# A transformer block with routed experts on one core: MLP rows normed on ScalarE a pair ahead, deeper buffers, and part of the expert weighing moved to GpSimd

## The chip, the cores and the metric

One core of a Trainium2 chip runs the whole program. The metric is device time in microseconds (us) of one execution; less is better. The kernel is written in Bass: each engine (TensorE = PE, VectorE = DVE, ScalarE = ACT, GpSimd = POOL, SyncE = SP) has its own instruction stream in program order, and the streams meet only at semaphores, whose waits and increments stand in the code.

## The reference

The input x is (512, 32, 8, 8). Four steps follow each other, cut here to their core:

```python
def conv_block(v):                                       # on ln_c(x)
    h = ln(conv2x2(v)); h = h + attention(ln(h))         # 512 images x 16 tokens x 128
    return h + gelu(ln(h) @ w1 + b1) @ w2 + b2           # MLP 128 -> 512 -> 128
x  = x + conv_block(ln_c(x))
u  = ln_t(t);  p = softmax(u @ router_w)                 # t: x as rows of 32 channels
t  = t + sum over the top 2 of 8 experts: p_k / sum(p) * (u @ expert_w[k])
x  = x + blur5x5(ln_c(x))
t  = t + recurrence(batch_norm(ln_t(t) @ W.T), V)        # 64 steps with a sigmoid
```

## The kernel before, in words

The work is 16 quads (`QUADS`) of 128 partitions x 512 columns, held in SBUF for the whole run (`XA` input, `H2` rows). There are three phases with a barrier between them: `attention_phase` (to about 318 us), `rows_phase` (to about 794 us) and `recurrence_phase`. The change lies in `rows_phase` (L704) alone.

`rows_phase` takes the quads in 8 pairs and is a software pipeline written out by hand: every engine runs a loop of 19 iterations, and `stages(i)` (L760) says which pair each stage works on in iteration i. The stages before are `a` = i (MLP), `f` = i-1 (norm of the 32-channel rows, routing logits), `g` = i-2 (top-2 choice, gate weights), `m` = i-8 (eight experts), `n` = i-9 (rows plus experts, norm ahead of the blur), `b` = i-10 (blur), `c` = i-11 (last projection). So iterations 0 to 7 are the MLP stretch, 8 and 9 the joint, 10 to 15 the expert stretch, 16 to 18 the tail. The order of the calls in each engine's loop is the order of its queue.

The MLP stretch, iteration a. For a quad q, DVE takes statistics of the pair ahead (`stats_u`, L1214), the root (`rsqrt`, L89: eleven small dependent instructions, shared with the variance of stage f, so that `rsqrt_of` covers 40 columns), and writes the normed rows into `hn` (`norm_u`, L1231, four TENSOR_SCALAR on 128x128). PE turns them (`turn_u`, L773), ACT copies them out with gain and shift (`keep_uT`, L998), and then come eight steps per pair: `up` (L782, into banks 1 to 3), `gelu` on ACT (L990, into `mid`), `down` (L791, into banks 4 and 5). DVE adds the result to the rows (`add_mlp`, L1241). In the same iteration stage f runs `total_e`, POOL `center_e`, ACT `square`, DVE `variance_e`, the root, POOL `scale_e`, PE `turn_e` (L802), ACT `keep_xT`, PE `route` (L814); stage g runs `choose_first`, `choose_second`, ACT `half_tanh`, DVE `weights`, POOL `split` (L1149), PE `turn_parts` (L824), ACT `keep_parts`. Before, the DVE order is: add_mlp(2f+1), total_e, stats_u(a+1), choose_first, variance_e, root, norm_u(2a+2), choose_second, add_mlp(2a), weights, norm_u(2a+3). On PE, `turn_u(2a+2)` comes after four steps, `turn_parts` before step 6, `turn_e` before step 7, `route` after step 7.

The expert stretch, iteration m. For each expert e, PE spreads the gate weights over the rows (`gate`, L835, banks 4 and 5, one per quad of the pair), DVE multiplies each bank with the input rows into a buffer of two halves (`weigh`, L1318), and PE multiplies by the expert's matrix and sums all eight in banks 0 to 3 (`share`, L846). ACT copies the sum out (`keep_m`), PE turns it (`turn_m`, L864), DVE adds it to the rows in `x2a` (`add_experts`, L1329), and the blur of the pair before (`blur_rows`, L879) reads `x2a` too, so `add_experts(p)` waits for `blurred` of p-1. The norms around the blur go through DVE `total`, POOL `center`, ACT `square`, DVE `variance`, ACT `guess`, DVE `rstd`, POOL `scale`.

## Time and profile before

| what | value |
|---|---|
| median of 3 runs | 871.33 us (869.22 to 872.4) |
| profiled execution, its own time | 864.82 us |
| its span, first to last instruction | 863.0 us |
| busy PE / DVE / ACT / POOL, share of the span | 71% / 66% / 36% / 28% |
| mean granted TensorE clock | 0.855 of full |

How to read the rows. A timeline row gives start, length, engine, line, operation, what it writes and reads, how many instructions are merged, and in brackets how long the engine stood idle before and which instruction released it. A row of the windows view gives the stretch, its length, the busy time of PE, PE's weight loads, DVE, ACT and POOL (instructions in parentheses), then the granted TensorE clock (1.00 is 2.4 GHz, 0.50 is 1.2 GHz), the share of the DMA engines and GB/s. A row of the lines view gives the group and its count, the busy time, the mean ns of one, and the idle time ahead.

### The profile page before, as it was taken

Reading aid. Unit: us, or ns where it says so; the run is one execution under the profiler, and the core shown is the slowest. Engines: PE = TensorE matmul, PEld = TensorE weight load, DVE = VectorE, ACT = ScalarE, POOL = GpSimd, SP = SyncE. Lnnn points to the kernel's source line nnn. Section 1 sums busy time; section 2 is a strip of 40 time slices with the busy share of each in tenths; the row PEclk is TensorE's granted clock in tenths of the full one; section 3 lists DMA queues with packets and bytes.
Section 4 is the critical chain, followed back from the end, with each engine's and each line's share of the span. In section 5 each row is a group of like instructions: output and inputs, shape, how many; then the busy total and the mean of one; then the engine's idle time right before and its main releaser. Section 6 shows DMA issues by size and latency. Waiting matters only on the chain. (4 is left out here: it accounts for less than half of the span.)

```text
span 863.0 us, 16397 instructions
## 1 busy us (share of the span) xinstructions
PE 609.1 (71%) x6325; PEld 425.5 (49%) x6365; DVE 567.5 (66%) x1655; ACT 307.4 (36%) x673; POOL 238.1 (28%) x237
## 2 busy tenths in 40 slices
PE   3377696866957755796787677674667677665998
PEld 3265574654746543564565556331333343342786
DVE  3787877888688347656876666756777767741343
ACT  2143252542434322332343333112223433444455
POOL 0323223232232302323434435202233323331000
PEclk9696997988889586989999989666899989986998
DMA  6200000000000010000000000000000000000111
GB/s 230 99 2 1 1 0 0 0 0 0 0 0 2 1 38 1 0 1 1 0 1 1 1 0 1 2 1 2 2 2 2 3 2 2 2 2 0 50 74 74
DMA packets 2799, 12.91 MB, mean 15 GB/s; under 512 B 305, under 2 KB 561, under 8 KB 2097
## 3 DMA queue, kind: packets, MB, share of 16 engines
q1 hardware_dynamic: 2736, 12.06, 3.7%
q8 instruction: 42, 0.69, 0.3%
q14 instruction: 21, 0.16, 0.1%
HBM read 7.86 MB, written 4.19 MB: 14 GB/s over the span
## 5 line engine op out<-in xcount | busy, mean ns | idle before, releaser
L1326 DVE TENSOR_TENSOR f_mid<-banks,XA 128x512 f32<-128x512 f32 x128 | 82.1, 683 | 28.6 <-remote 22.7
L798 PEld LDWEIGHTS banks<-pack,f_mid 128*128 128x128 f32 x512 | 73.0, 206 | 33.9 <-issue 33.4
L238 PE MATMUL banks<-pack,a_xc 128*128 128x128 f32 x128 | 27.1, 363 | 77.7 <-DVE a_xc L541 64.6
L788 PE MATMUL banks<-f_hnT,pack 128*128 128x512 f32 x128 | 74.6, 670 | 0.9 <-ACT f_hnT L1002 0.9
L843 PE MATMUL banks<-f_pT,select 128*128 128x512 bf16 x89 | 38.4, 457 | 49.4 <-DVE f_mid L1326 44.1
L798 PE MATMUL banks<-pack,f_mid 128*128 128x128 f32 x512 | 72.6, 289 | 0.0
L995 ACT ACTIVATE f_mid<-banks,pack 128x512 f32<-128x512 f32 x64 | 43.8, 687 | 75.2 <-PE banks L788 74.1
L238 PEld LDWEIGHTS banks<-pack,a_xc 128*128 128x128 f32 x128 | 19.4, 184 | 82.4 <-DVE a_xc L541 69.4
L860 PE MATMUL banks<-f_mid,pack 32*32 32x256 f32 x2048 | 52.7, 445 | 6.6 <-DVE f_mid L1326 5.8
L1244 DVE TENSOR_TENSOR H<-banks,f_res 128x512 f32<-128x512 f32 x16 | 11.0, 687 | 63.6 <-PE banks L798 63.6
L843 PEld LDWEIGHTS banks<-f_pT,select 128*128 128x128 bf16 x128 | 10.1, 102 | 80.8 <-DVE f_mid L1326 67.7
L1550 DVE TENSOR_TENSOR H<-XA,Y 128x128 f32<-128x128 f32 x64 | 23.8, 373 | 37.5 <-ACT Y L1517 37.5
L410 ACT ACTIVATE a_xnT<-banks,pack 128x256 f32<-128x256 f32 x32 | 16.3, 560 | 86.6 <-PE banks L238 86.6
L1517 ACT ACTIVATE Y<-banks,r_bias 128x64 f32<-128x64 f32 x128 | 33.3, 310 | 26.9 <-PE banks L1500 26.1
L1492 PE MATMUL banks<-XN3T,r_wxsT 128*128 128x128 f32 (+1 forms) x124 | 40.1, 413 | 0.0
L1500 PE MATMUL banks<-Y,pack 128*128 128x64 f32 x256 | 39.4, 277 | 0.8 <-ACT Y L1517 0.7
L1500 PEld LDWEIGHTS banks<-Y,pack 128*128 128x128 f32 x256 | 34.0, 193 | 10.9 <-ACT Y L1517 10.2
L1123 POOL TENSOR_TENSOR f_xe<-H,f_emean 128x512 f32<-128x512 f32 x16 | 16.4, 1048 | 75.7 <-DVE f_emean L1252 75.7
L779 PE MATMUL banks<-pack,f_hn 128*128 128x128 f32 x64 | 12.8, 335 | 32.9 <-DVE f_hn L1237 32.9
L493 POOL TENSOR_TENSOR a_hr<-a_hv,a_half 128x8 f32<-128x8 f32 x8 | 13.1, 1636 | 77.5 <-DVE a_hv L164 77.5
L1237 DVE TENSOR_SCALAR f_hn<-H,f_mv,f_rs 128x128 f32<-128x128 f32 x64 | 32.9, 575 | 0.3
L255 PE MATMUL banks<-a_xnT,pack 128*128 128x256 f32 x128 | 32.9, 411 | 0.0
(227 smaller groups left out, 1470.4 us busy)
## 6 DMA issues: line engine op xcount, KB each, us to landing
XA<-in_x SPq DMA_DIRECT2D x4, 1024.0 KB, 4.9
out<-H SPq DMA_DIRECT2D x7, 512.0 KB, 2.6
pack<-in_pack SPq DMA_DIRECT2D x1, 1547.5 KB, 6.5
pack<-in_pack SPq DMA_DIRECT2D x1, 626.0 KB, 5.0
pack<-in_pack SPq DMA_DIRECT2D x1, 579.0 KB, 3.8
f_select<-in_select SPq DMA_DIRECT2D x1, 512.0 KB, 4.2
out<-H SPq DMA_DIRECT2D x1, 384.0 KB, 2.3
f_dist<-in_dist SPq DMA_DIRECT2D x1, 256.0 KB, 2.8
```

The lines of the kernel that those rows point to most:

```text
L238: mm = pe.transpose(dst[:, t * P:t * P + P], src[:, t * P:t * P + P], ident)
L255: mm = pe.matmul(dst[:, :, :, odd], w["pew"][:, (2 * odd + dy) * D:(2 * odd + dy + 1) * D], src[:, :, dy, :], start=(dy == 0), stop=(dy == 1))
L788: pe.matmul(bank(1 + g % 3), w["w1"][:, k * P:k * P + P], half(hnT, q % 2), start=True, stop=True)\
L798: mm = pe.matmul(bank(4 + q % 2)[:, t * D:t * D + D], mid[:, at:at + P], w["w2"][:, k * D:k * D + D], start=(k == 0 and t == 0), stop=(k = ...
L843: pe.matmul(bank(4 + l), select[:, e * P:e * P + P], pT[:, p * N2 + l * W:p * N2 + l * W + W], start=True, stop=True).then_inc(s[f"spread{ ...
L860: mm = pe.matmul(bank(j)[32 * t:32 * t + 32, 0:256], w["mix"][r, e * C:e * C + C], src, start=(e == 0), stop=(e == E - 1), skip_group_chec ...
L995: act.activation(mid[:, (g % 4) * W:(g % 4) * W + W], bank(1 + g % 3), ACT.Gelu, bias=w["b1"][:, k:k + 1]).then_inc(s["gelu_done"], 1)
L1237: last = dve.tensor_scalar(hn[:, k * D:k * D + D], H2[:, q * W + t * D:q * W + t * D + D], mv[:, 2 * k:2 * k + 1], rs[:, k:k + 1], ALU.sub ...
L1326: dve.tensor_tensor(yb[:, at:at + W], bank(4 + l), XA[:, p * N2 + l * W:p * N2 + l * W + W], ALU.mult)\
L1492: pe.matmul(slots(h, n, count), wxsT[:, :], steps(XN3T)[:, n // PPT, n % PPT:n % PPT + count, h * 32:h * 32 + 32, :], start=(n % GR == 0), ...
L1500: pe.matmul(slots(h, n, 1), w["vT"][:, :], Y[:, (n - 1) % YS, h * HALF:h * HALF + HALF], start=False, stop=True, skip_group_check=True).th ...
L1517: act.activation(Y[:, n % YS, h * HALF:h * HALF + HALF], slots(h, n, 1), ACT.Sigmoid, bias=bias[:, 0:1]).then_inc(s[f"y_done{h}"], 1)
```

## The change

In the MLP stretch: `norm_u` goes from DVE to ACT (Identity with scale = root and bias = -mean x root; the bias is one new DVE instruction, `shift`); statistics and root run one pair further ahead (`stats_u(i + 2)`), so `rs` has two slots; `choose_first` goes ahead of the statistics; on PE `turn_e` goes ahead of step 6, `route` between the up and the down of step 7, and `turn_parts` to step 1 of the next iteration, with a stage `h` = i-3 of its own (`keep_parts` too). In the expert stretch: the weighed buffer has three slots instead of two, the rows buffer `x2a` two instead of one, so `add_experts` waits for the blur of two pairs before; for experts 3 and 6 the second quad is copied from bank 5 by ACT (`lift`) and multiplied by POOL (`weigh_lifted`); calls on PE, DVE and POOL are reordered, on POOL `split` behind `center_b` and `center_r`.

```diff
+LIFTED = (3, 6)
-        mT, x2a, xb, yb = hn, hnT, res, mid
+        mT, xb = hn, res
+        ring, rows2 = (mid[:, 0:N2], mid[:, N2:2 * N2], sqe[:, :]), (hnT[:, :], xe[:, :])
+        up1 = sb("up1", W)
...
@@ PE loop
-                            if k == 6 and g is not None:
-                                turn_parts(g)
-                            if k == 7 and f is not None:
+                            if k == 1 and h is not None:
+                                turn_parts(h)
+                            if k == 6 and f is not None:
                                 turn_e(f)
                             if 8 * a + k + 2 < STEPS:
                                 up(8 * a + k + 2)
+                            if k == 7 and f is not None:
+                                route(f)
                             down(8 * a + k)
-                        if f is not None:
-                            route(f)
...
+                    if m is not None:
+                        gate(m, 1)
                     if b is not None:
                         blur_rows(b, min(b + 2, PAIR))
                     if m is not None:
-                        gate(m, 1)
+                        gate(m, 2)
...
@@ ACT
+                def norm_u(q):
+                    p = q // 2
+                    act.wait_ge(s["u_shift"], p + 1)
+                    if q >= 2:
+                        act.wait_ge(s["u_turned"], q - 1)
+                    for t in range(T):
...
+                        last = act.activation(hn[:, k * D:k * D + D], H2[...], ACT.Identity,
+                                              scale=rs[:, at:at + 1], bias=shift[...])
+                    last.then_inc(s["u_normed"], 1)
...
+                def lift(p, e):
...
+                    act.activation(up1[:, :], bank(5), ACT.Copy).then_inc(s["lift"], 1)
...
+                norm_u(0)
                 load_table(act, "gelu")
+                norm_u(1)
                 keep_uT(0)
...
+                            if k == 0 and a + 1 < PAIR:
+                                norm_u(2 * a + 2)
...
                             if k == 4 and a + 1 < PAIR:
+                                norm_u(2 * a + 3)
...
                     if c is not None:
                         keep_stats(c)
+                    if m is not None:
+                        lift(m, 6)
@@ POOL
+                def weigh_lifted(p, e):
...
+                    pool.tensor_tensor(half(ring[k % 3], 1), up1[:, :], XA[...], ALU.mult).then_inc(s["pooled"], 1)
...
-                    if g is not None:
-                        split(g)
...
                     if b is not None:
                         center_r(b)
+                    if m is not None:
+                        weigh_lifted(m, 3)
+                    if g is not None:
+                        split(g)
                     if n is not None:
                         scale("b", xb, n)
+                    if m is not None:
+                        weigh_lifted(m, 6)
@@ DVE
-                    for l in range(2):
+                    for l in range(1 if e in LIFTED else 2):
...
-                    if p:
-                        dve.wait_ge(s["blurred"], p)
+                    if p >= 2:
+                        dve.wait_ge(s["blurred"], p - 1)
...
-                    if ahead:
-                        stats_u(a + 1)
                     if g is not None:
                         choose_first(g)
+                    ahead = i + 2 < PAIR
+                    if ahead:
+                        stats_u(i + 2)
+                    if n is not None:
+                        add_experts(n)
+                    if m is not None:
+                        weigh(m, 1)
...
-                    if ahead:
-                        norm_u(2 * a + 2)
...
-                    if ahead:
-                        norm_u(2 * a + 3)
```

## Rows read from the trace of the kernel before

**Rows 1.** Windows view, core 0: MLP iteration 1, 2 to 6, 7, then the joint.
```profile
353.96:379.51 25.55, 18.78 (x95) 13.50 (x93) 14.88 (x42) 8.11 (x12) 8.73 (x8) 0.80 0.00 1
379.51:519.62 140.11, 103.02 (x600) 77.53 (x600) 99.32 (x291) 49.71 (x71) 54.56 (x60) 0.93 0.00 1
519.62:542.46 22.84, 17.94 (x112) 14.70 (x112) 13.88 (x33) 8.59 (x12) 11.41 (x12) 0.93 0.00 1
542.46:573.72 31.26, 19.70 (x316) 9.43 (x322) 21.18 (x48) 3.40 (x6) 6.23 (x8) 0.67 0.00 1
573.72:603.15 29.43, 15.31 (x285) 5.97 (x288) 20.29 (x41) 5.07 (x7) 6.19 (x8) 0.65 0.01 1
...
628.53:753.17 124.64, 89.64 (x1795) 44.33 (x1818) 91.95 (x160) 46.28 (x91) 41.07 (x40) 0.92 0.01 2
753.17:794.60 41.43, 22.69 (x188) 13.30 (x188) 12.58 (x23) 19.32 (x42) 12.31 (x13) 0.78 0.00 1
```

**Rows 2.** Timeline of DVE and POOL in MLP iteration 2, one row of 7.
```profile
379.51 0.69 DVE L1244 TENSOR_TENSOR H<-banks,f_res 128x512 f32<-128x512 f32 x1 [10.08 <-PE banks L798]
...
384.98 0.41 DVE L1274 TENSOR_REDUCE f_m<-banks 128x32 f32<-128x256 f32 x1
...
387.32 1.21 DVE L1256 TENSOR_REDUCE f_es<-f_sqe 128x32 f32<-128x1024 f32 x1
...
390.92 0.20 DVE L108 SCALAR_TENSOR_TENSOR f_rs<-f_tmp_p,f_rs 128x40 f32<-128x40 f32 x1
391.15 2.69 DVE L1237 TENSOR_SCALAR f_hn<-H,f_mv,f_rs 128x128 f32<-128x128 f32 x4
391.20 2.05 POOL L1131 TENSOR_TENSOR f_xe<-f_xe,f_rs 128x512 f32<-128x512 f32 x2 [4.99 <-DVE f_rs L108]
...
523.24 0.95 DVE L1278 SCALAR_TENSOR_TENSOR f_wt<-f_d,pack 128x256 f32<-128x256 f32 x1
```

**Rows 3.** Timeline of PE, and of ACT's gelu, in the MLP stretch.
```profile
343.80 0.69 ACT L995 ACTIVATE f_mid<-banks,pack 128x512 f32<-128x512 f32 x1 [1.06 <-PE banks L788]
...
376.61 1.04 PE L811 MATMUL banks<-pack,f_xe 128*128 128x128 f32 x8
...
380.20 1.97 PE L820 MATMUL banks<-pack,XA 128*128 128x32 f32 x16 [0.80 <-ACT XA L1014]
...
393.99 0.66 PE L779 MATMUL banks<-pack,f_hn 128*128 128x128 f32 x4 [4.34 <-DVE f_hn L1237]
...
401.28 0.62 PE L832 MATMUL banks<-ident,f_parts 128*128 128x128 bf16 x8 [1.50 <-POOL f_parts L1158]
```

**Rows 4.** Windows view, single microseconds after PE's two idle spells of iteration 2.
```profile
395.00:396.00 1.00, 1.00 (x2) 0.34 (x1) 0.93 (x3) 0.46 (x1) 0.00 (x0) 0.50 0.00 0
...
402.00:403.00 1.00, 1.00 (x6) 0.54 (x5) 0.00 (x0) 0.15 (x1) 0.92 (x2) 1.00 0.00 0
```

**Rows 5.** Lines view, whole span: the nearest relatives of what is added.
```profile
L1326 DVE TENSOR_TENSOR f_mid<-banks,XA 128x512 f32<-128x512 f32 x128 | 82.1, 683 | 28.6 <-remote 22.7 <-PE banks L843 5.2
...
L1138 POOL TENSOR_TENSOR f_res<-H,XA 128x512 f32<-128x512 f32 x16 | 20.4, 1277 | 0.0
L441 ACT ACTIVATE a_kblk<-a_kT,pack 128x128 f32<-128x128 f32 x64 | 19.5, 395 | 0.0
...
L457 ACT ACTIVATE a_sq<-banks 128x512 f32<-128x512 f32 x16 | 8.8, 595 | 5.6 <-PE banks L341 5.6
...
L426 ACT ACTIVATE a_xsT<-banks,pack 128x128 f32<-128x128 f32 x16 | 6.9, 454 | 2.7 <-PE banks L285 2.7
...
L116 ACT ACT_TABLE_LOAD x4 | 5.1, 1283 | 2.0 <-PEq L67 1.3 <-PEq L1658 0.7
```

**Rows 6.** Timeline of DVE in the joint (iteration 9) and the expert stretch (iteration 12).
```profile
593.78 1.22 DVE L1352 TENSOR_REDUCE f_b_s<-f_sqb 128x32 f32<-128x1024 f32 x1 [5.54 <-ACT f_sqb L1008]
...
658.29 1.29 DVE L1335 TENSOR_TENSOR f_hnT<-banks,H 128x512 f32<-128x512 f32 x2 [3.39 <-PE banks L895]
...
662.20 1.01 DVE L1347 TENSOR_SCALAR f_r_mean<-f_r_s 128x32 f32<-128x32 f32 x1
```

More of the change, by code:

```diff
@@ L701, with lifted @@
 STEPS = QUADS * (MLP // P)
+LIFTED = (3, 6)
+def lifted(k):
+    return len(LIFTED) * (k // E) + sum(e < k % E for e in LIFTED)
 def rows_phase(core, w, d, blur, select, ident16, banks, XA, H2, XN3T, stats):
@@ L725, in rows_phase @@
         NV = 2 * T + G2
-        var, rs, tmp_p, tmp_t = (sb(n, NV) for n in ("var", "rs", "tmp_p", "tmp_t"))
+        var, tmp_p, tmp_t = (sb(n, NV) for n in ("var", "tmp_p", "tmp_t"))
+        rs, shift = sb("rs", 2 * NV), sb("shift", 4 * T)
         es1, emean = sb("es1", G2), sb("emean", G2)
@@ L840, in gate @@
                         pe.wait_ge(s["parts_kept"], p + 1)
+                    k = E * p + e
                     for l in range(2):
-                        pe.wait_ge(s[f"weighed{l}"], E * p + e)
+                        if l and k and (k - 1) % E in LIFTED:
+                            pe.wait_ge(s["lift"], lifted(k))
+                        else:
+                            pe.wait_ge(s[f"weighed{l}"], k - lifted(k) if l else k)
                         pe.matmul(bank(4 + l), select[:, e * P:e * P + P], pT[:, p * N2 + l * W:p * N2 + l * W + W],
@@ L960, in _ @@
                         share(m, 0)
-                        gate(m, 2)
                         share(m, 1)
                         gate(m, 3)
+                        share(m, 2)
                     if b is not None:
@@ L966, in _ @@
                     if m is not None:
-                        share(m, 2)
                         gate(m, 4)
@@ L970, in _ @@
                         gate(m, 5)
-                    if a is None and g is not None:
-                        turn_parts(g)
+                        share(m, 4)
+                    if a is None and h is not None:
+                        turn_parts(h)
                     if a is None and f is not None:
@@ L977, in _ @@
                     if m is not None:
-                        share(m, 4)
                         gate(m, 6)
@@ L996, in gelu @@
                                    bias=w["b1"][:, k:k + 1]).then_inc(s["gelu_done"], 1)
+                def norm_u(q):
[4 more added lines that the diff above has]
+                    for t in range(T):
+                        k = (q % 2) * T + t
+                        at = (p % 2) * NV + k
+                        last = act.activation(hn[:, k * D:k * D + D], H2[:, q * W + t * D:q * W + t * D + D], ACT.Identity,
+                                              scale=rs[:, at:at + 1], bias=shift[:, (p % 2) * 2 * T + k:(p % 2) * 2 * T + k + 1])
+                    last.then_inc(s["u_normed"], 1)
                 def keep_uT(q):
@@ L1158, in split @@
                     pool.tensor_tensor(part(2), tiles_in(rest), part(1), ALU.subtract).then_inc(s["parts"], 1)
+                def weigh_lifted(p, e):
+                    k = E * p + e
+                    pool.wait_ge(s["lift"], lifted(k + 1))
+                    if k >= 3:
+                        pool.wait_ge(s["shared"], k - 2)
+                    pool.tensor_tensor(half(ring[k % 3], 1), up1[:, :], XA[:, p * N2 + W:p * N2 + N2], ALU.mult)\
+                        .then_inc(s["pooled"], 1)
                 def center_b(p):
@@ L1226, in stats_u, with root @@
                                       1e-5, None, ALU.add).then_inc(s["u_var"], 1)
-                def rsqrt_of(lo, hi, n):
-                    rsqrt(dve, rs[:, lo:hi], var[:, lo:hi], tmp_p[:, lo:hi], tmp_t[:, lo:hi], s["rsq"], n)
-                def norm_u(q):
-                    dve.wait_ge(s["rsq"], RSQRT_STEPS * (q // 2 + 1))
-                    if q >= 2:
-                        dve.wait_ge(s["u_turned"], q - 1)
-                    for t in range(T):
-                        k = (q % 2) * T + t
-                        last = dve.tensor_scalar(hn[:, k * D:k * D + D], H2[:, q * W + t * D:q * W + t * D + D],
-                                                 mv[:, 2 * k:2 * k + 1], rs[:, k:k + 1], ALU.subtract, ALU.mult)
-                    last.then_inc(s["u_normed"], 1)
+                def root(lo, hi, n):
+                    at = (n % 2) * NV
+                    if n >= 2 and lo == 0:
+                        dve.wait_ge(s["u_normed"], 2 * n - 2)
+                    if n >= 5:
+                        dve.wait_ge(s["e_normed"], 2 * (n - 4))
+                    rsqrt(dve, rs[:, at + lo:at + hi], var[:, lo:hi], tmp_p[:, lo:hi], tmp_t[:, lo:hi], s["rsq"], n)
+                    if lo == 0:
+                        dve.wait_ge(s["rsq"], RSQRT_STEPS * (n + 1))
+                        at2 = (n % 2) * 2 * T
+                        dve.scalar_tensor_tensor(out=shift[:, at2:at2 + 2 * T], in0=mv[:, :].rearrange("p (t k) -> p t k", k=2)[:, :, 0],
+                                                 scalar=-1.0, in1=rs[:, at:at + 2 * T], op0=ALU.mult, op1=ALU.mult)\
+                           .then_inc(s["u_shift"], 1)
                 def add_mlp(q):
@@ L1400, in _ @@
                     if ahead or f is not None:
-                        lo, hi = 0 if ahead else 2 * T, NV if f is not None else 2 * T
                         if ahead:
-                            dve.wait_ge(s["u_var"], a + 2)
-                        rsqrt_of(lo, hi, i + 1)
+                            dve.wait_ge(s["u_var"], i + 3)
+                        root(0 if ahead else 2 * T, NV if f is not None else 2 * T, i + 2)
                     if n is not None:
-                        add_experts(n)
-                        total("b", x2a[:, :], n)
+                        total("b", rows2[n % 2], n)
+                    if m is not None:
+                        weigh(m, 2)
                     if b is not None:
```

111 lines of the change are left out of this document (60 added, 51 removed).

## The prediction

> **What bounds the kernel now.** I read the windows view first, because every engine is busy less than three quarters of the span and an average says nothing of a stage. Cut at iteration ends, it shows in the MLP stretch 140.11 us for five iterations, 28.02 each, with PE busy 103.02 (20.6 each), DVE 99.32 (19.9), ACT 9.9 and POOL 10.9 each [rows 1]: none is full, so a chain sets the pace. The timelines show which. In full flow PE needs 0.69 + 1.06 = 1.75 us for an up and a down, seen in the pitch of gelu, so 14.0 for the eight steps; with two turns at 0.66, turn_e 1.04, route 1.97 and turn_parts 0.62 a pair costs 18.9 at most [rows 3]. The other 9 us are waits and what follows them. PE stands 4.34 us for the normed rows, 0.80 for the kept rows ahead of route and 1.50 for the parts [rows 3]. After the long one the granted clock is 0.50, half speed; after the 1.50 it is 1.00 [rows 4]. The normed rows are late because DVE makes them at the end of its list: from add_mlp at 379.51 it goes through totals and statistics to choose_first at 384.98, variance at 387.32, the end of the root at 391.12, and only then the rows, at 2.69 us for four because POOL scales at the same moment (391.20) [rows 2].
>
> In the expert stretch five iterations take 124.64 us, 24.93 each, with PE busy 17.9 and DVE 18.4 [rows 1]. DVE's idle time has one large piece: 3.39 us ahead of add_experts, which waits for the blur of the pair before to leave the only rows buffer [rows 6]. In the joint the largest is 5.54 us, where the variance waits for a square whose rows POOL centres only after split, by the order of its queue [rows 6].
>
> **MLP stretch, part by part.** The eight norm instructions per pair leave DVE. On ACT one is between 395 ns (scale from memory, rows in SBUF) and 454 ns (scale and bias from memory) [rows 5]; it has both, so I take 454: 1.8 us a quad, 3.6 a pair. ACT then is busy 13.5 of about 20 us; that hides it, and if ACT were late, up and down would wait for gelu. The new shift instruction and its wait, some 0.4 us, come after the root and delay only choose_second. Running the statistics a pair ahead means that turn_u finds its rows ready: the 4.34 us wait goes, and the slow clock behind it. turn_parts works on parts made an iteration earlier, and route has an up between itself and the copy: those waits go too.
>
> What is late next is turn_e, moved from after step 6 to ahead of it. The chain runs add_mlp, totals, choose_first, statistics, variance, root: the same instructions as before in another order, so the root ends 391.12 - 379.51 = 11.6 us after add_mlp, and POOL's scaling of 2.05 ends at 13.75 [rows 2]. choose_first now runs while POOL centres, and one of its instructions then took 0.95 us; the same in another iteration adds up to 0.9: 14.6 [rows 2]. PE reaches turn_e after 0.66 + 10.5 + 0.66 + 0.62 = 12.4 and waits 2.2 us. Behind it come turn_e 1.04, two up-down steps 3.5 and route 1.97, together 21.1; call the iteration 21.2. The wait lies between the 1.50 that kept the clock and the 4.34 that lost it, nearer the first, so I take the full clock. At half clock four microseconds of work would cost some 2 us more in each of five iterations: 10 in all, the upper bound. If there is no wait at all, an iteration is PE's 18.9: 11.5 less in all, the lower bound.
>
> Sums: iterations 2 to 6 give 140.1 - 106.0 = 34.1. Iteration 1 has no choice and no parts: its root is early enough, so PE's own 18.9 - 0.6 = 18.3 stands against 25.55: 7.3. Iteration 7 has no statistics ahead, lacks two ups (half of 1.75 each) and a turn: 18.9 - 1.75 - 0.66 = 16.5 against 22.84: 6.3. At the start a price: ACT's table load of 1.28, hidden now, and a second quad's norm of 1.8 stand ahead of the first copy [rows 5]: -3.0. **MLP: 44.7 us gained.**
>
> **Expert stretch.** The second rows buffer takes away the 3.39. Two of sixteen multiplications leave DVE: 2 x 0.64 (0.683 less the overlap of two in a row) = 1.3 [rows 5]. That makes 24.93 - 4.7 = 20.2. In their place stand a copy on ACT, nearest row 595 ns, and a multiplication on POOL, 1277 for two full SBUF operands [rows 5], so a lifted quad takes 1.9 us in two queues instead of 0.68 in one. The third slot in the ring lets DVE go on to the next expert meanwhile. For expert 3 cover exists: turn_x2 stands on PE. For expert 6 the lift is queued on ACT behind keep_stats, four activations, and behind the lift stand guess and with it DVE's rstd and the last weigh. I walked the queues with these lengths and find the last share some 0.5 us late, and take 0.5 more for small DVE instructions that meet POOL, as one of 0.18 us took 1.01 in the row [rows 6]: 21.2. Gain in iterations 11 to 15 is 5 x 3.7 = 18.6, in 10 the same 3.7. The Trainium skill, GPSIMD Engine Reference, Engine selection, says that elementwise work on a tile belongs on VectorE, with GpSimd about 2x slower for two inputs. The rows give 1277 against 683, 1.9x [rows 5]; by the page a lifted quad would be 0.1 us dearer, 1.6 in all, an estimate from that page.
>
> In the joint, centring ahead of split takes the 5.54 away in iteration 9; about 0.6 comes back behind the lift: 4.9. Iteration 8 (31.26) keeps its long run of choice, variance and root on DVE; parts and turn_e find their inputs ready: 3.8, the least sure term, between 0 and 6. The tail has the same wait for the blur once: 3.0. **Expert stretch, joint and tail: 34.0 us gained.**
>
> **The sum.** 44.7 + 34.0 = 78.7. The durations come from an execution of 864.82 us (863.0 span and 1.8 around it), so 786.1 for such a one. The median of the runs shown is 871.33, 6.5 above it; carried over unchanged that gives 792.6, and I say 792.
>
> **Rivals.** *The lift takes the place of the blur wait.* If expert 6 holds the last share back by as much as the blur held DVE, iterations 10 to 15 stay near 24.9: 792 + 22.3 = 814. For it: two more in-order queues, POOL then scaling the r rows behind it. Against: both have 15 us idle per iteration [rows 1]. Here POOL's added work also meets DVE's small instructions; each such meeting cost 0.8 us [rows 6]. The Trainium skill, SBUF — State Buffer, Who interferes with whom, says a DVE instruction with two SBUF inputs and a GpSimd one that reads SBUF exclude each other; the stretched rows agree (0.95 and 1.01 us).
>
> *The root's chain stays the pace of the MLP stretch.* If contention and the half clock lengthen it, iterations come to 24.6: 792 + 17 = 809. For: turn_e really does wait. Against: the chain has been timed whole. *Both:* 831.
>
> *Slower:* ACT becomes the bound of the MLP stretch, its norms ahead of gelu in the queue. To undo 78.7 us over seven iterations each would have to be 21.2 + 11.2 = 32.4 us, so ACT's eight norms 22.5, 2.8 us each. That is six times the row; from there on it is slower, at 3 us each about 881. *No effect:* if the norm still waits for a root in its own iteration, the 28 us stay and the rest is lost in the lift: 870.
>
> **Chances.** Forecast 0.58 (own range 773 to 804); lift 0.15; root's chain 0.15; both 0.07; slower 0.03; no effect 0.02. The range 773 to 819 leaves out "both", the last two and the ends. Low end: PE's own pace in the MLP stretch (11.5) and 8 more where contention and the lift cost nothing. Some 0.5% is what a measurement of this kernel can tell from no change; faster 0.95, same 0.02, slower 0.03.
>
> **What would show it.** Right: PE's wait ahead of turn_u gone, 1 to 3 us ahead of turn_e in its place, MLP iterations near 21 with the clock close to 1.00, ACT's norm at 0.4 to 0.46; expert iterations near 21 with add_experts released by turn_m. Wrong: a granted clock of 0.50 behind turn_e, gelu late, gate 7 or share 6 waiting over 2 us for the lift or for POOL, joint iterations as long as before.

## The result, and the profile after

The changed kernel takes 806.59 us in the median of four runs (795.36 to 806.9), against 870.28 of the kernel before in the same comparison: a ratio of 0.9235, 95% interval 0.9152 to 0.9317. The profiled execution took 795.36 us (span 793.6, granted clock .864), 69.5 less than the 864.82 that the prediction summed against. Runs of one and the same kernel differ by some 10 us in the attention phase ahead of all this: MLP iteration 1 begins at 353.62 in this profile and at 363.01 in a repeat of the same kernel, and from there on the stages of the two agree. So experiments are compared below by stage times, cut where the prediction cut them. Ratios leave out runs more than 1.5% above the fastest of the same kernel, which for late_from2 below are the three longer of its six.

Windows view after: start and end, length, busy time of PE, PE's weight loads, DVE, ACT and POOL (instructions), granted clock; MLP iteration 1, 2 to 6, 7, joint 8 and 9, then 11 to 15.

```profile
353.62:372.27 18.65, 18.16 (x114) 13.65 (x113) 9.57 (x35) 11.75 (x20) 8.75 (x8) 1.00 0.00 1
372.27:469.79 97.52, 92.83 (x595) 70.26 (x593) 83.09 (x238) 63.48 (x109) 56.84 (x58) 1.00 0.00 1
469.79:487.72 17.93, 16.46 (x111) 12.81 (x109) 14.08 (x33) 7.91 (x11) 12.05 (x13) 1.00 0.00 1
487.72:516.99 29.27, 19.19 (x306) 7.43 (x306) 21.23 (x46) 4.31 (x7) 10.20 (x13) 0.65 0.01 2
516.99:544.19 27.20, 16.02 (x289) 6.55 (x288) 20.37 (x39) 6.05 (x9) 8.71 (x10) 0.79 0.01 2
566.96:685.20 118.24, 97.11 (x1820) 47.80 (x1818) 87.29 (x150) 50.96 (x100) 53.74 (x50) 0.87 0.01 2
```

Against [rows 1], PE fills nearly all of the MLP stretch now: iterations 2 to 6 take 19.50 each with PE busy 18.6 of them, at the full clock. The expert stretch has lost only 6.4 us in five iterations, and its PE is *busier* than before (97.1 against 89.6) at a lower clock (.87 against .92). The stage sums:

| stretch | gain forecast, us | gain measured, us |
|---|---|---|
| up to the end of the first odd add_mlp | -3.0 | 0.3 |
| MLP iteration 1 | 7.3 | 6.9 |
| MLP iterations 2 to 6 | 34.1 | 42.6 |
| MLP iteration 7 | 6.3 | 4.9 |
| iteration 8 | 3.8 | 2.0 |
| iteration 9 | 4.9 | 2.2 |
| iteration 10 | 3.7 | 2.6 |
| iterations 11 to 15 | 18.6 | 6.4 |
| tail, up to the next phase | 3.0 | 0.0 |
| last phase | 0 | 1.4 |
| sum | 78.7 | 69.4 |

**MLP.** Timeline of PE, DVE and POOL in iteration 4, which began at 411.35 (in brackets: idle time before, and what ended it).

```profile
415.40 0.70 DVE L1350 TENSOR_TENSOR f_sel<-f_wt,f_wm 128x256 f32<-128x256 f32 x1
...
418.37 0.17 DVE L1290 TENSOR_SCALAR f_var<-f_mv 128x8 f32<-128x8 f32 x1
...
419.02 0.60 PE L788 MATMUL banks<-pack,f_hn 128*128 128x128 f32 x4
...
422.05 0.20 DVE L108 SCALAR_TENSOR_TENSOR f_rs<-f_tmp_p,f_rs 128x40 f32<-128x40 f32 x1
...
422.33 2.23 POOL L1182 TENSOR_TENSOR f_xe<-f_xe,f_rs 128x512 f32<-128x512 f32 x2 [3.92 <-DVE f_rs L108]
...
423.53 0.63 PE L823 MATMUL banks<-pack,f_xe 128*128 128x128 f32 x4 [0.41 <-POOL f_xe L1182]
424.62 0.66 PE L823 MATMUL banks<-pack,f_xe 128*128 128x128 f32 x4 [0.47 <-POOL f_xe L1182]
...
427.83 1.97 PE L830 MATMUL banks<-pack,XA 128*128 128x32 f32 x16
```

turn_u (L788) and route (L830) wait for nothing; where 4.34 us stood [rows 3] there is no wait. The only wait left is the two pieces ahead of turn_e (L823), 0.88 us in all, and the clock stays at 1.00 behind it. An iteration is 19.54, so PE's own work in it is 18.66. That the chain to turn_e sets the pace, and not PE, shows in iteration 2, where turn_parts has nothing to turn yet:

```profile
384.45 0.63 PE L823 MATMUL banks<-pack,f_xe 128*128 128x128 f32 x4 [0.90 <-POOL f_xe L1182]
```

PE has half a microsecond less to do there, waits that much longer (0.90 and 0.47) and takes the same 19.54.

**End of an expert iteration.** Timeline of all engines in iteration 13, and the windows view of two stretches of it (the 1.00 and 0.50 behind the busy times are the granted clock).

```profile
632.26 0.22 ACT L1097 ACTIVATION_READ_ACCUMULATOR f_scratch<-banks 128x1 f32 x1
632.36 0.61 ACT L1088 ACTIVATE f_up<-banks 128x512 f32<-128x512 f32 x1
...
633.02 0.39 PE L859 MATMUL banks<-f_pT,select 128*128 128x512 bf16 x1 [0.68 <-ACT f_up L1088]
633.05 1.27 POOL L1216 TENSOR_TENSOR f_mid<-f_up,XA 128x512 f32<-128x512 f32 x1 [3.49 <-ACT f_up L1088]
...
633.38 0.99 DVE L692 TENSOR_TENSOR f_r_a<-f_r_guess,f_r_nv 128x32 f32<-128x32 f32 x1 [1.49 <-ACT f_r_guess L1064]
...
634.46 0.73 PE L879 MATMUL banks<-f_mid,pack 32*32 32x256 f32 x32 [1.05 <-POOL f_mid L1216]
...
634.74 1.28 DVE L1392 TENSOR_TENSOR f_sqe<-banks,XA 128x512 f32<-128x512 f32 x2
...
636.17 1.17 PE L879 MATMUL banks<-f_sqe,pack 32*32 32x256 f32 x32 [0.98 <-DVE f_sqe L1392]
```
```profile
629.00:634.00 5.00, 3.73 (x40) 1.19 (x40) 3.12 (x5) 3.26 (x11) 1.51 (x2) 1.00 0.00 0
636.00:638.00 2.00, 1.83 (x34) 0.45 (x34) 0.04 (x2) 0.50 (x1) 0.95 (x1) 0.50 0.03 8
```

Read it from the top. The lift (L1088) begins only when the last of keep_stats' reads is through; PE's gate 7 waits 0.68 for it; POOL's weighing (L1216) begins at 633.05; guess r stands behind the lift, and DVE's first instruction on it, 0.19 us long elsewhere, takes 0.99 and ends with POOL's; the last weighing (634.74) and share 7 (636.17) come that much later. PE stands 0.68 + 1.05 + 0.98 = 2.71 us between 632 and 637, and share 7 and what follows run at half speed: 1.17 for what takes 0.73 a moment earlier. That is how PE's busy time grows.

**Iteration 9 and the tail**, timelines of POOL, PE and DVE; the last row is of the kernel before, the same project as the row ahead of it.

```profile
538.81 2.05 POOL L1242 TENSOR_TENSOR f_res<-f_res,f_b_rstd 128x512 f32<-128x512 f32 x2
540.82 1.26 POOL L1216 TENSOR_TENSOR f_sqe<-f_up,XA 128x512 f32<-128x512 f32 x1
...
542.23 0.73 PE L879 MATMUL banks<-f_sqe,pack 32*32 32x256 f32 x32 [3.89 <-POOL f_sqe L1216]
...
687.50 1.48 DVE L1401 TENSOR_TENSOR f_xe<-banks,H 128x512 f32<-128x512 f32 x2 [3.78 <-PE banks L895]
688.18 2.74 PE L908 MATMUL banks<-f_res,blur 32*128 32x256 f32 x32
...
691.86 2.06 POOL L1225 TENSOR_TENSOR f_res<-f_xe,f_b_mean 128x512 f32<-128x512 f32 x2 [7.20 <-PE banks L914]
...
708.96 3.75 PE L944 MATMUL banks<-XN3T,pack 128*128 128x512 f32 x4 [1.21 <-ACT XA L1081]
```
```profile
778.27 1.96 PE L925 MATMUL banks<-XN3T,pack 128*128 128x512 f32 x4 [1.20 <-ACT XA L1048]
```

In iteration 9 POOL's weighing of expert 6 stands behind split and the scale, and PE waits 3.89 us for it; the lift itself was done by 537.89, but split had waited on POOL for PE's turn_parts and begun only at 536.48. In the tail the wait that the forecast took away is gone: add_experts is released by turn_m (L895), 2.30 us after the last pair's sum was kept (685.20) instead of 4.94. But POOL waits for the same blur: f_res has one buffer, and the centring that writes it (L1225), whose mean is ready at 690.45, stands until the blur is through at 691.6. The blur itself (L908) takes 2.74 instead of 2.01, at a granted clock of 0.50 at its start. The tail is ahead all the same: the sum of its last blur is copied out (f_x) 17.59 us after 685.20, before it was 20.75. These 3.2 us are lost again behind it. PE's turn of the r rows waits 1.36 for POOL's scaling of them, and its last project takes 3.75 us (708.96 to 712.71) at a granted clock of 0.50, before 1.96 (778.27 to 780.23) at 1.00; the guess of r, which stands behind keep_stats and so behind project, starts 28.70 after the sum, before 28.65. The tail takes 41.43 us as before.

### The profile page after: what moved, and what is told of

The parts are those of the page before. It is cut to its first block and busy times, and to the rows that moved or that the text cites. A ratio compares the mean times of both kernels' runs of the same rounds, so it can differ in the third digit from the quotient of the medians.

```text
span 793.6 us, 16509 instructions
## 1 busy us (share of the span) xinstructions
PE 604.6 (76%) x6365; PEld 416.9 (53%) x6365; DVE 540.1 (68%) x1594; ACT 339.0 (43%) x753; POOL 262.9 (33%) x253
## 5 line engine op out<-in xcount | busy, mean ns | idle before, releaser
L807 PEld LDWEIGHTS banks<-pack,f_mid 128*128 128x128 f32 x512 | 66.6, 192 | 26.8 <-issue 25.8
L797 PE MATMUL banks<-f_hnT,pack 128*128 128x512 f32 x128 | 67.2, 609 | 2.5 <-ACT f_hnT L1035 2.5
L807 PE MATMUL banks<-pack,f_mid 128*128 128x128 f32 x512 | 68.0, 276 | 0.0
L1392 DVE TENSOR_TENSOR f_mid<-banks,XA 128x512 f32<-128x512 f32 x76 | 49.4, 686 | 25.3 <-PE banks L859 24.6
L859 PE MATMUL banks<-f_pT,select 128*128 128x512 bf16 x128 | 49.1, 454 | 19.5 <-DVE f_mid L1392 10.7
L238 PEld LDWEIGHTS banks<-pack,a_xc 128*128 128x128 f32 x128 | 19.3, 184 | 82.5 <-DVE a_xc L541 69.5
L879 PE MATMUL banks<-f_mid,pack 32*32 32x256 f32 x1376 | 37.6, 447 | 13.1 <-POOL f_mid L1216 7.8
L859 PEld LDWEIGHTS banks<-f_pT,select 128*128 128x128 bf16 x128 | 10.8, 104 | 50.4 <-DVE f_mid L1392 20.1
L617 DVE TENSOR_TENSOR a_vblk<-banks,pack 128x512 f32<-128x512 f32 x32 | 22.1, 692 | 14.0 <-PE banks L299 10.8
L879 PEld LDWEIGHTS banks<-f_mid,pack 32*32 32x32 f32 x1376 | 13.8, 111 | 30.3 <-issue 15.6
L1392 DVE TENSOR_TENSOR f_sqe<-banks,XA 128x512 f32<-128x512 f32 x36 | 23.4, 686 | 8.9 <-PE banks L859 8.5
```

Of the source, the lines that this page charges most:

```text
L238: mm = pe.transpose(dst[:, t * P:t * P + P], src[:, t * P:t * P + P], ident)
L797: pe.matmul(bank(1 + g % 3), w["w1"][:, k * P:k * P + P], half(hnT, q % 2), start=True, stop=True)\
L807: mm = pe.matmul(bank(4 + q % 2)[:, t * D:t * D + D], mid[:, at:at + P], w["w2"][:, k * D:k * D + D], start=(k == 0 and t == 0), stop=(k = ...
L859: pe.matmul(bank(4 + l), select[:, e * P:e * P + P], pT[:, p * N2 + l * W:p * N2 + l * W + W], start=True, stop=True).then_inc(s[f"spread{ ...
L879: mm = pe.matmul(bank(j)[32 * t:32 * t + 32, 0:256], w["mix"][r, e * C:e * C + C], src, start=(e == 0), stop=(e == E - 1), skip_group_chec ...
L1392: dve.tensor_tensor(half(ring[(E * p + e) % 3], l), bank(4 + l), XA[:, p * N2 + l * W:p * N2 + l * W + W], ALU.mult)\
```

## Experiments

Sums are of iterations 11 to 15; the kernel before has 124.64, the changed one 118.24. Ratios are against the kernel before.

**a_same: the changed kernel again.** No edit.

> The changed kernel again, to have it beside the others on one chip. Expected 795 to 807 us, ratio to the kernel before 0.915 to 0.932; the expert iterations 11 to 15 near 23.6 us each.

Measured: 800.18 us (795.85 to 806.4, six runs), ratio 0.9209 [0.9157, 0.9262]; sum 118.24. Stage times repeat to some 0.05 us, so a difference of half a microsecond in an iteration can be read.

**no_lift: both quads of all experts weighed on VectorE.**

```diff
-LIFTED = (3, 6)
+LIFTED = ()
-                    if m is not None:
+                    if m is not None and 6 in LIFTED:
                         lift(m, 6)
```

The same condition stands ahead of lift 3 and of the two weigh_lifted.

> No expert is lifted: DVE weighs both quads of all eight, all else of the change kept. Theory (the two lifts take back what the freed rows buffer gives: expert 6's copy is queued behind keep_stats, the guess and DVE's rstd behind it, and POOL's multiplication blocks rstd): expert iterations 11 to 15 fall from 23.6 to about 22.2 us, iteration 9 loses its 3.9 us wait for POOL, 8 to 12 us less in all than the changed kernel. Rival (the lift pays as forecast, something else, such as the clock, holds the iterations): DVE's two more multiplications cost 1.3 us in each of 8 iterations, about 10 us more.

Measured: 777.03 us (776.05 to 786.9, six runs), ratio 0.8988 [0.8936, 0.9041]; sum 104.98, three of the five at 20.2; iteration 9 23.24. DVE and PE at the end of iteration 13:

```profile
620.80 0.19 DVE L692 TENSOR_TENSOR f_r_a<-f_r_guess,f_r_nv 128x32 f32<-128x32 f32 x1 [0.40 <-ACT f_r_guess L1064]
...
622.79 0.73 PE L879 MATMUL banks<-f_sqe,pack 32*32 32x256 f32 x32 [1.30 <-DVE f_sqe L1392]
```

Without the lift rstd takes 0.19 again, the waits for ACT and POOL are gone, and share 7 runs at full speed. The lifts as placed cost 13.3 us in these five iterations and 4.0 in iteration 9. The two iterations of 22.1 and 22.3 have granted clocks of 0.88 and 0.90, the other three 1.00. What the lifts were to save is hardly there: the lines view gives DVE 45.5 us of weighing in the five iterations against 51.4, 1.18 saved in each; but the rstd line takes 4.9 instead of 1.0, and in all DVE's busy time falls by 0.15 an iteration (87.29 against 88.04).

**lift3, lift6: one lift alone.**

```diff
-LIFTED = (3, 6)
+LIFTED = (3,)
```

In lift6 it is (6,).

> Only expert 3 is lifted, expert 6 is weighed on DVE. Theory (expert 6 is the dear one, 3 has cover under turn_x2): as fast as without any lift or up to 4 us faster, iterations 11 to 15 at 21.5 to 22.2 us. Rival (each lift costs about the same): half way between the changed kernel and the one without lifts, about 5 us under the changed kernel.

> Expert 3's second quad is weighed on VectorE as before; expert 6's keeps its lift (ScalarE's copy, GpSimd's weighing). If expert 6 alone carries the cost, because its lift stands on ScalarE ahead of the guess of r at the end of an iteration and its weighing on GpSimd blocks rstd, iterations 11 to 15 stay near those with both lifts: 23.2 to 24.2 us each (sum 116 to 121), TensorE's granted clock .85 to .88 there, iteration 9 near 27, rstd at 0.9 to 1.0 us, total about 800. If the two lifts share it (each a part of the load on ScalarE and GpSimd), iterations 11 to 15 come out half way to the version with no lift, 21.5 to 22.5 each (sum 108 to 112), total about 785.

Measured: lift3 783.43 us (778.75 to 789.64, six runs), ratio 0.9016 [0.8968, 0.9064], sum 104.31, rstd 0.18 to 0.19; lift6 792.19 us (791.48 to 803.12, four runs), ratio 0.9156 [0.9080, 0.9231], sum 115.18, iteration 9 27.09. Expert 3's lift alone adds nothing to the sum (its iterations are 20.6 to 21.6, none at 22); expert 6's alone carries 10.2 of the 13.3 us and all of iteration 9's loss, and the other 3.1 come only with both. That lift3's total is 6.4 us above no_lift's does not speak against this: in its profiled run MLP iteration 1 begins at 363.82, in no_lift's at 353.14.

**guess_first: guess r ahead of lift 6 in ACT's queue.**

```diff
+                    if b is not None:
+                        guess("r", b)
                     if m is not None:
                         lift(m, 6)
-                    if b is not None:
-                        guess("r", b)
```

> Both experts lifted; on ScalarE the guess of the r rows goes ahead of expert 6's copy. Theory A (the queue order is the cost: guess behind the lift, then DVE's rstd blocked for 0.8 us by POOL's multiplication, then the last weigh): iterations 11 to 15 fall from 23.6 to 22.2 us or less each. Theory B (the half clock that follows PE's small waits is the cost, and POOL still releases share 6): they stay within 0.5 us of 23.6.

Measured: 784.29 us (784.06 to 784.67, four runs), ratio 0.9028 [0.8961, 0.9095]; sum 108.70.

```profile
629.16 0.19 DVE L692 TENSOR_TENSOR f_r_a<-f_r_guess,f_r_nv 128x32 f32<-128x32 f32 x1 [0.99 <-ACT f_r_guess L1064]
...
629.67 0.39 PE L859 MATMUL banks<-f_pT,select 128*128 128x512 bf16 x1 [1.44 <-ACT f_up L1088]
629.69 1.29 POOL L1216 TENSOR_TENSOR f_mid<-f_up,XA 128x512 f32<-128x512 f32 x1 [3.68 <-ACT f_up L1088]
629.72 1.28 DVE L1392 TENSOR_TENSOR f_sqe<-banks,XA 128x512 f32<-128x512 f32 x2
...
631.13 0.73 PE L879 MATMUL banks<-f_mid,pack 32*32 32x256 f32 x32 [1.07 <-POOL f_mid L1216]
```

Of rstd's three instructions two are through when POOL begins and none is stretched, and the last weighing runs beside POOL's instead of behind it. Gate 7 and share 6 still wait (1.44 and 1.07); share 7 doesn't. Two swapped lines are worth 9.5 us. In the tail no lift stands and this edit changes no order; the last blur's sum comes after 17.62 us as in the changed kernel, but the last project takes 1.96 us again, and the tail 38.33 instead of 41.43. So the 3.1 us that the changed kernel's tail lost behind the blur are the slow clock's.

**after_fill: the changed kernel, with products whose result is never read where PE waits** (four ahead of gate 7, six ahead of share 6, six ahead of share 7).

```diff
+                        warm(4)
                         gate(m, 7)
+                        warm(6)
                         share(m, 6)
+                        warm(6)
                         share(m, 7)
```

> Both experts lifted as in the changed kernel; PE does 16 small filler multiplications (256 bf16 columns, result never read) while it waits ahead of gate 7, share 6 and share 7. Theory B (2.4 of the 3.7 us that the lifts cost in each iteration is PE at half clock): the clock of iterations 11 to 15 rises from 0.87 to 0.97 or more and each falls from 23.6 to 21.0 to 21.8 us, 9 to 13 us less in all. Theory A (the chain of waits is the cost): at most 0.5 us less per iteration, or more by the filler's own 1.7 us.

Measured: 793.94 us (784.27 to 799.28, four runs), ratio 0.9102 [0.9013, 0.9191]; sum 109.29, all five at 21.86, clock 1.00. rstd still takes 0.99. So of the lift's cost the chain itself keeps 21.86 - 20.2 = 1.7 us an iteration (20.2 being no_lift's at the full clock), and the slow clock that its waits bring is worth the rest, 23.65 - 21.86 = 1.8.

**project_late: the same lifts, moved off the wait.** The next pair's project goes from ahead of gate 6 to behind gate 7, and ACT takes lift 6 and guess r ahead of keep_stats (a wait for the statistics of the pair before is added to turn_r).

```diff
                     if m is not None:
                         gate(m, 7)
+                    if c is not None:
+                        project(c, b)
                     if m is not None:
                         share(m, 6)
...
-                    if c is not None:
-                        keep_stats(c)
                     if m is not None:
                         lift(m, 6)
                     if b is not None:
                         guess("r", b)
+                    if c is not None:
+                        keep_stats(c)
```

> Both lifts kept; the next pair's router product (project) is moved behind expert 7's gate, and ScalarE takes lift 6 and the guess of r ahead of the statistics' copy, so that the lift no longer waits for project. If the end of the iteration is paced by the chain from project to the statistics, the lift, the guess of r, rstd and the last weighings, taking project and the copy out of its head brings TensorE's waits ahead of shares 6 and 7 down by 1 us or so together, the clock up, and iterations 11 to 15 to 21 to 22.5 us (sum 105 to 112). If what paces it is GpSimd's weighing of expert 6 alone (1.3 us, and rstd blocked beside it), wherever the lift stands, rstd stays at 0.9 to 1.0 us and iterations at 23.3 to 24.2 (sum 116 to 121); the statistics, later now, could also hold up the next pair's route, and then iterations pass 24.5.

Measured: 781.18 us (772.62 to 785.69, four runs); sum 100.89, iteration 9 27.29. Windows view of iterations 11 to 15, and the end of iteration 14:

```profile
570.82:671.71 100.89, 86.26 (x1820) 44.54 (x1818) 84.13 (x150) 51.55 (x101) 54.05 (x50) 1.00 0.01 2
```
```profile
646.29 0.60 ACT L1091 ACTIVATE f_up<-banks 128x512 f32<-128x512 f32 x1 [2.24 <-PE banks L859]
646.96 1.34 POOL L1219 TENSOR_TENSOR f_mid<-f_up,XA 128x512 f32<-128x512 f32 x1 [1.01 <-ACT f_up L1091]
...
647.06 0.68 DVE L1395 TENSOR_TENSOR f_mid<-banks,XA 128x512 f32<-128x512 f32 x1
...
647.71 0.64 DVE L692 TENSOR_TENSOR f_r_a<-f_r_guess,f_r_nv 128x32 f32<-128x32 f32 x1
647.80 0.61 PE L859 MATMUL banks<-f_pT,select 128*128 128x512 bf16 x2 [0.90 <-DVE f_mid L1395]
648.24 1.88 PE L946 MATMUL banks<-XN3T,pack 128*128 128x512 f32 x4
...
650.05 1.49 PE L879 MATMUL banks<-f_mid,pack 32*32 32x256 f32 x64
```

This is the best expert stretch of all, 20.2 an iteration, with both lifts in it and better than either theory gave it. The lift waits for the spread of its own expert alone. POOL's weighing is over at 648.30, and PE is busy with project (to 650.12) while DVE finishes rstd and makes the last weighing (to 650.00); shares 6 and 7 then run without a wait. POOL still stretches rstd (0.64), and nothing is late by it. The tail takes 36.12 us, 5.3 less than the changed kernel's, at full speed in its last project too. Which of the moves gives how much was not told apart, and no run has this order without lifts.

**late_from2: project_late, with no lift in iterations 8 and 9.**

```diff
 def is_lifted(k):
-    return k % E in LIFTED
+    return k % E in LIFTED and k // E >= 2
```

> As project_late (project behind expert 7's gate, lift 6 and the guess of r ahead of the statistics' copy), and the lifts are made from the third pair on: in iterations 8 and 9, where GpSimd also splits the last pairs' gate weights, both quads of experts 3 and 6 are weighed on VectorE. If the 27.3 us of iteration 9 come from expert 6's lifted weighing standing behind the split and the scale on GpSimd (TensorE waited 3.9 us for it there), iteration 9 returns to 23.0 to 23.5 us, iteration 8 stays at 28.9 to 29.4, iterations 11 to 15 stay at 20.1 to 20.4 (sum 101), and the total is 3 to 5 us under project_late: 768 to 774 in a run whose attention phase is the shorter one, 778 to 784 in the other. If something else in iteration 9 is as long (the late project, or a fallen clock), it stays at 26 to 27 us and the total at 772 to 778 or 782 to 786.

Measured: 776.53 us (769.13 to 783.29, six runs), ratio 0.8884 [0.8804, 0.8963]; iteration 9 23.26, sum 102.71 (iteration 11 took 21.93, the other four 20.1 to 20.4), the tail 36.12 as in project_late. It is the best of all kernels here: the three shorter of its runs take 769.13 to 771.54, the four shorter of no_lift's 776.05 to 777.3, project_late's shortest 772.62. Iteration 9's loss was made by the lift; that it was by its place behind split is read from POOL's rows above.

**nolift_fill: no lift, and the filler of after_fill.**

> No lift, and sixteen products per iteration put in where TensorE waits, whose result is never read. Without lifts iterations 11 to 15 were 22.1, 20.2, 20.2, 20.2 and 22.3 us: two of them had a stretch at the half clock. If those two, and iteration 10 (21.8) and the joint (29.0), are long only because the clock had fallen, filling the waits brings all of 11 to 15 to 20.0 to 20.5 (sum 100 to 103, from 105) at a granted clock of 0.98 to 1.00, and the total 2 to 6 us under the version with no lift: 771 to 775. If the filler stands in the way of products that were ready (its own time 1.0 to 1.7 us per iteration at the full clock), iterations come to 21 to 22 (sum 105 to 110) and the total to 777 to 783.

Measured: 777.1 us (775.88 to 786.85, six runs), ratio 0.8983 [0.8923, 0.9042]; sum 101.50, at 20.24 to 20.52 each, clock 1.00. The two long iterations of no_lift were the clock's, as the first theory had it; but iteration 10 (23.28 against 21.77) and 9 (24.13 against 23.24) grew, and the total is that of no_lift, above the 771 to 775 of that theory. At the full clock the stretch takes 101.50 without lifts, with filler and the change's order, and 100.89 with lifts in project_late's order; no_lift's three undisturbed iterations are 20.18 to 20.20, project_late's 20.10 to 20.37. So no gain of the lifts themselves can be seen beyond some 0.1 us an iteration, and that difference is not the lift's alone.

**nolift_x1, nolift_ring2: no lift, and one of the other two buffers taken back.**

```diff
-        ring, rows2 = (mid[:, 0:N2], mid[:, N2:2 * N2], sqe[:, :]), (hnT[:, :], xe[:, :])
+        ring, rows2 = (mid[:, 0:N2], mid[:, N2:2 * N2], sqe[:, :]), (hnT[:, :], hnT[:, :])
```

That is nolift_x1; in nolift_ring2 the ring loses sqe and rows2 keeps both, and in each the waits are set to the fewer buffers.

> No lift and one rows buffer as before, so add_experts waits for the blur of the pair before; ring of three and the new order kept. Theory (the second rows buffer is what gains in the expert stretch, 3.4 us by the row of before): iterations 11 to 15 go from 20.2 (without lift) to 22.5 to 24 us. Rival (the new order of the gates covers it, as expert 1 stands behind it either way): under 1 us per iteration.

> No lift and two slots for the weighed rows instead of three; second rows buffer and new order kept. Theory (the ring only serves the lifted experts, DVE is never two experts ahead of PE's share without them): iterations 11 to 15 within 0.3 us of 20.2. Rival (DVE runs ahead at the start of an iteration, where shares 0 and 1 come after the blur): 0.5 to 2 us more per iteration.

Measured: x1 801.63 us (801.15 to 811.31, four runs), ratio 0.9262 [0.9171, 0.9353], sum 121.09; ring2 789.8 us (783.99 to 795.64, four runs), ratio 0.9114 [0.9021, 0.9207], sum 110.19. One row of x1, DVE in iteration 14:

```profile
643.66 1.29 DVE L1401 TENSOR_TENSOR f_hnT<-banks,H 128x512 f32<-128x512 f32 x2 [3.82 <-PE banks L914]
```

That is the wait of [rows 6] again, 3.82 us, and it costs 16.1 us in the five iterations, 3.2 each; in the tail the last blur's sum comes 2.6 later (22.43 against 19.86). The third slot of the ring is worth 1.0 each with no lift at all: the theory that it only serves the lifted experts fell.

**norm_dve: the MLP norm back on VectorE**, a pair ahead as in the change.

```diff
-                            if k == 0 and a + 1 < PAIR:
-                                norm_u(2 * a + 2)
...
+                    if a is not None and a + 1 < PAIR:
+                        norm_u(2 * a + 2)
                     if m is not None:
                         weigh(m, 0)
```

The first two lines are ACT's, the rest DVE's; the odd quad's norm goes likewise to DVE, ahead of add_mlp, and so do the first pair's ahead of the loop.

> The normed rows are written by DVE again, four instructions a quad, but from statistics a pair ahead; the first quad's stand ahead of choose_first, the second's ahead of add_mlp; the prologue is as before. Theory (the chain of DVE to the root sets when turn_e can start, so both the look-ahead and the move to ScalarE count): PE waits 1.1 to 3 us more ahead of turn_e, MLP iterations 2 to 6 go from 19.5 to 20.6 to 22.5 us, 4 to 16 us more in all. Rival (the look-ahead alone is the gain, DVE has room): MLP iterations stay within 0.4 us, and the total is 0 to 2 us less for the shorter prologue.

Measured: 815.79 us (815.29 to 828.01, six runs), ratio 0.9404 [0.9361, 0.9447]; iterations 2 to 5 at 24.0 to 24.2 instead of 19.54. PE in iteration 3:

```profile
411.58 0.63 PE L823 MATMUL banks<-pack,f_xe 128*128 128x128 f32 x4 [3.37 <-POOL f_xe L1176]
412.68 1.11 PE L823 MATMUL banks<-pack,f_xe 128*128 128x128 f32 x4 [0.47 <-POOL f_xe L1176]
413.58 1.91 PE L797 MATMUL banks<-f_hnT,pack 128*128 128x512 f32 x2
```

The norms lengthen the chain to turn_e, whose first wait goes from 0.41 to 3.37; behind it an up takes 1.91 instead of 1.02. Of the 4.5 us an iteration, 3.0 are the wait and the rest is the slower clock behind it. So the early rows alone are not the gain of the MLP stretch: against norms that stand ahead of the root in DVE's queue, moving them to ACT is worth 4.5 us in a full iteration, more than the theory had put on it, because the clock falls behind the longer wait. Norms made a pair ahead on DVE but behind the root, where the chain to turn_e does not hold them, were not run.

## Why the prediction was right, and where it was not

The direction held, and the total lies inside the range, though by luck: 792 was forecast and 806.59 measured, above the 804 at which the forecast's own range ended; in the profiled execution 786.1 against 795.36. Two errors of opposite sign stand in that sum, 10 us too little in the MLP stretch with its start (54.7 against 44.7) and 20.8 too much behind it (13.2 against 34.0).

**MLP stretch: the mechanism was right, two terms were too dear.** "PE's wait ahead of turn_u gone, 1 to 3 us ahead of turn_e in its place": the first is so, the second came out at 0.88 where 2.2 was computed. The chain was put at 14.6 us after add_mlp and measures 424.56 - 411.35 = 13.2; PE reaches turn_e 11.8 after it, not 12.4. Of that 1.4, 0.9 had been added for choose_first beside POOL, of which one instruction shows some 0.3 (0.70 at 415.40, 0.43 in the kernel before); the statistics' last instruction had been left at the 1.12 that it took before and takes 0.17; and POOL's scaling is 0.2 longer (2.23). PE's own pace is 18.66, not 18.9. An iteration is 19.50 in the mean instead of 21.2. The full clock, chosen against a bound of 10 us, was right. ACT's norm, put at 454 ns, has a mean of 482 in the lines view, and hides as said. The start was put at 3.0 us of loss.

```profile
329.87 1.65 ACT L1027 ACTIVATE f_hn<-H,f_shift,f_rs 128x128 f32<-128x128 f32 x4 [7.58 <-DVE f_shift L1304]
...
332.83 1.65 ACT L1027 ACTIVATE f_hn<-H,f_shift,f_rs 128x128 f32<-128x128 f32 x4
...
335.19 3.43 PE L797 MATMUL banks<-f_hnT,pack 128*128 128x512 f32 x4 [2.51 <-ACT f_hnT L1035]
```

The table load and the second quad's norm do stand ahead of the first copy, 2.9 us, and PE waits 2.51. But the first root ended 1.4 us earlier (by 329.63, against 331.02 before), and the first pair's sums come 0.3 earlier: the net cost was about 1.1. Part of the rest came back on PE, whose granted clock rose from 0.50 to 1.00 within 338 to 339, before within 339 to 340; the forecast had no such term. Iteration 7 gained 4.9, not 6.3: PE waits 1.36 us there, 1.14 of it ahead of turn_e, where the forecast had put none.

**Expert stretch: the step that failed is the lift's price.** "I walked the queues with these lengths and find the last share some 0.5 us late, and take 0.5 more for small DVE instructions that meet POOL." Taken out, the lifts were worth 13.3 us in five iterations, 2.7 each, and 3.8 between usual iterations (20.2 against 24.0). The forecast had the order right, lift behind keep_stats, guess and rstd behind the lift. What it missed: rstd is not merely 0.5 longer but held until POOL is done (0.99, ending with POOL's weighing), so that the last weighing starts behind POOL's instead of beside it; the three short waits of PE that this leaves, 2.71 us together, bring the slow clock, which the forecast allowed for in the MLP stretch and not here; and the 1.3 us saved on DVE shrink to 0.15. The sign that the forecast had named for this, gate 7 or share 6 waiting over 2 us, came in iteration 9 alone (3.89); in the rows of iteration 13 shorter waits were enough, 0.68 and 1.05, with 0.98 ahead of share 7. So the rival "the lift takes the place of the blur wait" came nearly true in its place: 23.65, where 21.2 was forecast and 24.9 was the rival's, at a chance of 0.15. The total still held since the rival "root's chain" did not come with it, and the MLP stretch gave back 10: that two errors met is the luck in it.

The other terms: the second rows buffer, put at 3.39, costs 3.2 an iteration when taken back, so that term was right. The third slot, not priced, is worth 1.0. Iteration 9 takes 23.24 without lifts, 6.2 less than the 29.43 before, and 23.25 and 23.06 with a buffer taken back as well, so the buffers are not what gains there; the re-ordered centring, to which the forecast gave the gain, was not taken back alone. The lift took 4.0 of it, where 0.6 was allowed; its place behind split in POOL's queue was the miss. Iteration 8, the least sure, gave 2.0, inside its 0 to 6. The tail's 3.0 came out as 0.0, though the term itself was right: up to the last blur the tail is 3.2 us ahead, and guess_first, which has the same order there and the last project at full speed, keeps 3.1 of it. What took the gain is the slow clock behind the blur, for which the forecast had no term.

**Open.** Which half of project_late's edit matters more; why the attention phase, which the change leaves alone, has two lengths; what gave the last phase its 1.4 us (it comes again in a_same and norm_dve, in the other versions only in part or not at all); why iteration 10 stays near 22 or above in every version. Iteration 11, where it is near 22 (no_lift, late_from2), has a granted clock of 0.88.

## What to carry to other kernels

An instruction moved to an idle engine cost its place in that engine's queue here, rather than its time: the same two lifts cost 13.3 us behind a copy that waits for PE, and nothing that can be seen ahead of it. When a move leaves PE several short waits close together, look at the granted clock behind them before adding them up, and see whether work that is due anyway (here the next pair's product) can stand in the gap. When a buffer is doubled to end a wait, list everything else that waits for the same reader, and follow the time gained to the end of the stage: in the tail GpSimd's centring still waited for the blur, and what was gained at the blur was lost in a last product at half speed.

## What the runs showed of the hardware

A 128x32 VectorE instruction of 0.19 us took 0.99 beside GpSimd's 1.27 us weighing: it started at 633.38 and ended at 634.37, GpSimd's ran from 633.05 to 634.32. VectorE's 128x512 weighing from PSUM kept its 0.68 beside GpSimd's 1.34 (647.06). The Trainium skill, SBUF — State Buffer, Who interferes with whom, says that a VectorE instruction with two SBUF inputs contends with a GpSimd one that reads SBUF, by an exclusive lock, and one with at most one SBUF input does not (outside the two-port modes). These two rows agree with both halves; the forecast cited the first and priced it at 0.5 an iteration, where holding rstd to GpSimd's end gives 0.8 and delays all behind it. But a TENSOR_SCALAR, which reads one tensor from SBUF, is held too, in the kernel before:

```profile
383.94 1.12 DVE L1225 TENSOR_SCALAR f_var<-f_mv 128x8 f32<-128x8 f32 x1
```

It ends at 385.06, GpSimd's instruction beside it (383.76 to 385.03) just ahead of it; the same instruction takes 0.17 at 418.37 in the changed kernel. The 1.01 us row of [rows 6] is a TENSOR_SCALAR as well, so it is no instance of the rule on two inputs under which the forecast put it. Whether these ran in a two-port mode no run here shows.

The Trainium skill, GPSIMD Engine Reference, Engine selection, would leave the weighing on VectorE. With the change's placing the runs agree (104.98 without the lifts, 118.24 with them); off the waits they hardly tell the two apart (101.50 and 100.89, in two orders).

After the three waits of 0.68, 1.05 and 0.98 us between 632 and 637 the granted clock was 0.50, the lower of its two levels. With filler in those gaps, which left waits of 0.53, 0.40 and 0.22 and the same 0.99 of rstd, it was 1.00 through the whole stretch:

```profile
641.81 0.39 PE L859 MATMUL banks<-f_pT,select 128*128 128x512 bf16 x1 [0.53 <-ACT f_up L1096]
...
643.26 0.73 PE L879 MATMUL banks<-f_mid,pack 32*32 32x256 f32 x32 [0.40 <-POOL f_mid L1224]
...
644.96 0.73 PE L879 MATMUL banks<-f_sqe,pack 32*32 32x256 f32 x32 [0.22 <-DVE f_sqe L1400]
```

These are PE's rows in after_fill's iteration 13; by its windows view the granted clock from 570 to 670 us was 1.00.
